# A gated long convolution with two routed experts, on one core: convolution in two blocks of 256 tokens, router in groups of two and six batches, x loaded once, the norm's scaling on ScalarE, and a new order of all jobs

### What is the reference?

```
xn  = layernorm(x)
uv  = silu(xn @ uv_w);  u, v = split(uv)              # 128 -> 256
s   = (u * T(v)) @ o_w                                # T: Toeplitz product over the 512 tokens, by channel
rw  = softmax(mean_tokens(xn) @ Wr + br)              # one routing per batch
two = top_k(rw, 2);  w = softmax of the two values
h   = gelu(xn @ W1[e] + b1[e]);  o = h @ W2[e] + b2[e]  # 128 -> 512 -> 128, for the two experts e
y   = xn + sum_e w[e] * o[e]
g   = silu(layernorm(y) * gamma + beta)
out = x + s * g
```

### Which lines change?

**The convolution** is done in two blocks of 256 tokens (NB = 2, H = 256) in place of one of 512, with a transform of half the size (KC is now 2, NC is gone). The filter is cut in three pieces: a block with itself, and each block with the other from either side. So A_sb holds three filters, and each block's transform is multiplied by two of them, for the two blocks of the output, and added into Y. transform(q) has 6 fast matmuls of 512 columns in place of 12 (again 8 calls); transform_back(b) has 8 plain matmuls of 128 columns in place of 8 of 256; products has 6 instructions (s = 0) or 8 (s = 1) on 1024 elements each in place of 6 on 512. lags has two more matmuls of 256 columns; filter_spectrum, in all, 8 of 128 and 16 of 256 in place of 32 of 128.

**The router** runs for batches 0 and 1, then for 2 to 7 (GROUPS). **x** has eight slots and is loaded once, all at the start. **The norm of y** is scaled by ScalarE (y_affine, four ACTIVATEs with a scale and a bias by token), for which POOL makes minus mean times root in two more instructions; DVE then has two instructions of 512 with gamma and beta. Three of eight batches of x are normalised on ScalarE too. DVE's first step of result is a job of its own (weight), and tanh has six places to write to. **The order** of all jobs is new: tables by tile for PE, ACT, DVE and POOL. Jobs of tile -2 stand ahead of hidden(0), those of -1 behind hidden(1). The spare matmuls are 10 in place of 22. The u and v projections of batches 0 and 1 stand ahead of hidden(0), those of 2 to 7 in a burst at tile 4, and they wait for all eight xT_lo. The Silu table is loaded first, then Gelu, Silu, Gelu: four loads in place of three.

```diff
+H = S // 2
+NB = S // H
+KC = H // P
+LC = H // P
+LAGS = 6
...
+GROUPS = [range(0, 2), range(2, B)]
+FIRST = GROUPS[1][0]
...
+PE_JOBS = by_tile({
+    ("product", 0): [-1.87, 1.01, 4.01, 4.12], ("bias", 0): [-1.86, 1.02],
+    ("spectrum", 0): [8.01, 8.02], ("forth", 0): [8.03, 11.01, 16.01, 21.01, 31.02, 40.01, 47.01, 53.01],
+    ("back", 0): [32.01, 33.01, 36.01, 36.03, 60.01, 62.01, 63.01, 63.04],
+    ("mixed", 0): [33.02, 36.02, 36.04, 39.01, 62.02, 63.03, 63.05, 63.06]})
+ACT_JOBS = by_tile({
...
+    ("lags", 0): [9.02], ("y_affine", 0): [10.02, 21.01, 30.01, 36.01, 46.01, 53.01, 62.02, 63.05],
+    ("gate", 0): [10.04, 28.01, 35.01, 36.03, 51.01, 57.01, 63.01, 63.07], ("filter", 0): [10.05, 10.06],
+    ("odd", 0): [34.02, 36.02, 38.01, 39.02, 62.01, 63.02, 63.04, 63.06]})
...
+    ("sum", 0): [7.03, 17.02, 26.01, 32.04, 42.01, 49.01, 60.01, 63.02],
+    ("norm", 0): [8.01, 25.02, 32.03, 33.03, 48.03, 54.01, 62.01, 63.05],
+    ("weight", 0): [8.02, 27.01, 33.02, 35.01, 50.01, 60.02, 62.02, 63.08],
+    ("products", 0): [8.03, 12.01, 18.01, 27.02, 39.01, 43.01, 50.02, 55.01],
+    ("conv", 0): [33.01, 35.02, 36.01, 38.01, 61.01, 62.03, 63.04, 63.06],
+    ("result", 0): [34.01, 36.02, 37.01, 41.01, 63.01, 63.03, 63.07, 63.09]})
...
-        NX = NR = 4
+        NX = B
...
+            for b in GROUPS[1]:
+                load_x(b)
+                if b == FIRST:
+                    for dst, src in ((b1_sb, b1), (b2_sb[:], b2)):
+                        sp.dma_start(dst, src).then_inc(late_in, 16)
...
+            def x_affine(b):
+
+                act_e.wait_ge(xn_done, b)
+                act_e.wait_ge(mr_done, b + 1)
+                if b >= 2:
+                    act_e.wait_ge(xT_ps, b - 1)
+                for t in range(NT):
+                    last = nc.scalar.activation(xn[:, b % 2, t], x_ring[:, b, t], ACT.Identity,
+                                                bias=mr[:, t, b:b + 1], scale=rstd[:, b, t:t + 1])
+                last.then_inc(xn_done, 1)
+
+            def y_affine(b):
+
+                act_e.wait_ge(ynmr_done, b + 1)
+                if b >= 2:
+                    act_e.wait_ge(weight_done, b - 1)
+                for t in range(NT):
+                    last = nc.scalar.activation(zb[:, b % 2, t], YT_PS[:, t * D:(t + 1) * D], ACT.Identity,
+                                                bias=ynmr[:, t:t + 1], scale=yrstd[:, t:t + 1])
+                last.then_inc(y_read, 1)
 
             def router_copies(g):
...
-            def inverse_root(out_r, var, n):
+            def inverse_root(out_r, var, mean, neg_mean, n):
                 step(nc.gpsimd.tensor_scalar(root[:, 0:n], var, EPS, None, ALU.add))
+                step(nc.gpsimd.tensor_scalar(neg_mean, mean, -1.0, None, ALU.mult))
...
+                lo = NB - 1 - s
+                a_re, a_im = (bcast(A_sb[:, kc, ri, lo:lo + NB].unsqueeze(2), [P, NB, GB, D]) for ri in range(2))
+                v_re, v_im = (bcast(V_RI[ri][:].rearrange("p (b d) -> p b d", b=GB).unsqueeze(1), [P, NB, GB, D])
+                              for ri in range(2))
+                y_re, y_im = Y[:, kc, 0], Y[:, kc, 1]
+                if q < KC * NB and s == 0:
+                    dve.wait_ge(A_done, 2 * (kc + 1))
+                if q == KC * NB:
+                    dve.wait_ge(eo_ps, GB)
                 if q >= 1:
                     dve.wait_ge(Y_done, q)
                 dve.wait_ge(vre_ps, q + 1)
-                nc.vector.tensor_tensor(prod[:, 0], v_re, a_re, ALU.mult)
-                nc.vector.tensor_tensor(prod[:, 1], v_re, a_im, ALU.mult).then_inc(vre_read, 1)
+                if s == 0:
+                    nc.vector.tensor_tensor(y_re, v_re, a_re, ALU.mult)
+                    nc.vector.tensor_tensor(y_im, v_re, a_im, ALU.mult).then_inc(vre_read, 1)
+                else:
+                    nc.vector.tensor_tensor(part[0], v_re, a_re, ALU.mult)
+                    nc.vector.tensor_tensor(part[1], v_re, a_im, ALU.mult).then_inc(vre_read, 1)
+                    dve.wait_ge(vre_read, q + 1)
+                    nc.vector.tensor_tensor(y_re, y_re, part[0], ALU.add)
+                    step(nc.vector.tensor_tensor(y_im, y_im, part[1], ALU.add))
                 dve.wait_ge(vim_ps, q + 1)
-                nc.vector.tensor_tensor(prod[:, 2], v_im, a_im, ALU.mult)
-                nc.vector.tensor_tensor(prod[:, 3], v_im, a_re, ALU.mult).then_inc(vim_read, 1)
+                nc.vector.tensor_tensor(part[0], v_im, a_im, ALU.mult)
+                nc.vector.tensor_tensor(part[1], v_im, a_re, ALU.mult).then_inc(vim_read, 1)
+                dve.wait_ge(vim_read, q + 1)
+                nc.vector.tensor_tensor(y_re, y_re, part[0], ALU.subtract)
+                nc.vector.tensor_tensor(y_im, y_im, part[1], ALU.add).then_inc(Y_done, 1)
 
...
                 dve.wait_ge(y_read, b + 1)
-                for t in range(NT):
-                    last = nc.vector.scalar_tensor_tensor(out=zb[:, b % 2, t], in0=zb[:, b % 2, t],
-                                                          scalar=yrstd[:, t:t + 1], in1=bet[:],
-                                                          op0=ALU.mult, op1=ALU.add)
-                last.then_inc(zg_done, 1)
+                step(nc.vector.tensor_tensor(zb[:, b % 2], zb[:, b % 2], bcast(gam[:].unsqueeze(1), [P, NT, D]),
+                                             ALU.mult))
+                nc.vector.tensor_tensor(zb[:, b % 2], zb[:, b % 2], bcast(bet[:].unsqueeze(1), [P, NT, D]),
+                                        ALU.add).then_inc(zg_done, 1)
+
+            def gate_weight(b):
+
+                dve.wait_ge(th_done, b + 1)
+                w = th_ring[b % NTH]
+                nc.vector.scalar_tensor_tensor(out=w, in0=w, scalar=1.0, in1=zb[:, b % 2],
+                                               op0=ALU.add, op1=ALU.mult).then_inc(weight_done, 1)
 
...
+                pe.wait_ge(xlo_done, b + 1 if b < FIRST else B)
+                if b == FIRST:
+                    pe.wait_ge(xmean_done, 2)
                 if b == 0:
-                    pe.wait_ge(xlo_done, B)
...
+                for cc in range(LC):
+                    nc.tensor.matmul(A_PS[2 * cc][:], act[:, cc * P:(cc + 1) * P],
+                                     ow_v[:, 0:4].rearrange("p q d -> p (q d)"), start=True, stop=True)
+                    last = nc.tensor.matmul(A_PS[1][:, cc * 2 * D:(cc + 1) * 2 * D], act[:, cc * P:(cc + 1) * P],
+                                            ow_v[:, 4:6].rearrange("p q d -> p (q d)"), start=True, stop=True)
...
-                    o = (kc % 2) * 2 * D + ri * D
+                    ps = A_PS[2 * kc + ri]
                     for lc in range(LC):
-                        last = nc.tensor.matmul(A_PS[kc // 2][:, o:o + D],
-                                                lag_sb[:, lc, ri, kc * P:(kc + 1) * P],
-                                                teto[:, lc % 2, 2 * (lc // 2) + ri],
-                                                start=(lc == 0), stop=(lc == LC - 1))
-                if kc == KC - 1:
-                    last.then_inc(A_ps, 1)
+                        nc.tensor.matmul(ps[:, 0:D], lag_sb[:, lc, ri, col], teto[:, lc, ri],
+                                         start=(lc == 0), stop=(lc == LC - 1))
+                    for near in range(2):
+                        for lc in range(LC):
+                            last = nc.tensor.matmul(ps[:, D:3 * D], lag_sb[:, lc, ri + 2 * near, col],
+                                                    teto[:, lc, 4 - 2 * near:6 - 2 * near].rearrange("p q d -> p (q d)"),
+                                                    start=(near == 0 and lc == 0),
+                                                    stop=(near == 1 and lc == LC - 1))
+                last.then_inc(A_ps, 1)
 
             def router_logits(g):
...
             warm(5)
             ones_router()
-            warm(6)
-            mean_rows(0)
-            warm(1)
-            mean_rows(1)
-            warm(1)
-            mean_rows(2)
-            transpose_x(0)
-            mean_rows(3)
-            router_logits(0)
-            warm(2)
-            router_hot(0)
-            warm(1)
-            router_bias(0)
-            warm(4)
-            router_picks(0)
...
-                    for c in range(NC):
-                        col = slice(kc * P, (kc + 1) * P)
-                        last = three(V_RI[ri][:], cs_hi[:, c, ri, col], cs_lo[:, c, ri, col],
-                                     pm_hi[:, ri, c].rearrange("p b d -> p (b d)"),
-                                     pm_lo[:, ri, c].rearrange("p b d -> p (b d)"),
-                                     start=(c == 0), stop=(c == NC - 1))
-                    last.then_inc(done, 1)
+                    three(V_RI[ri][:], cs_hi[:, ri, col], cs_lo[:, ri, col],
+                          pm_hi[:, ri, s].rearrange("p b d -> p (b d)"),
```

(10 more changed lines are left out.)

655 lines of the change are left out of this document (277 added, 378 removed), and 6 rows, old and new, of tables (ACT_JOBS, PE_JOBS).

### Where does the old version spend its time?

The page is one execution under the profiler, slowest core; times in us unless marked ns, Lnnn a source line. Parts: engine busy times, 40 slices in busy tenths (PEclk is TensorE's granted clock), DMA queues, the critical chain, the costliest instruction groups (busy, mean ns, idle before and its releaser), DMA issues.

```text
span 253.3 us, 3399 instructions
## 1 busy us (share of the span) xinstructions
PE 233.1 (92%) x1071; PEld 171.1 (68%) x1071; DVE 149.7 (59%) x467; ACT 103.6 (41%) x198; POOL 34.0 (13%) x53
## 2 busy tenths in 40 slices
PE   7989989799999999899999999999999999989823
PEld 6967546457666998479776777678776666756712
DVE  4655397735133436905465676877996786236484
ACT  1020757375274763961534233531334354223010
POOL 1830028211022002201000001001001001010100
PEclk9976999999599999999999999999999999999985
DMA  6143529723020750020342003200068100101002
GB/s 188 50 122 88 166 82 367 289 81 87 0 83 3 230 184 3 3 80 0 80 172 83 0 1 85 57 26 1 4 217 239 41 1 0 44 0 34 8 0 83
DMA packets 25154, 20.79 MB, mean 82 GB/s; under 512 B 1377, under 2 KB 22537, under 8 KB 24625
## 3 DMA queue, kind: packets, MB, share of 16 engines
q1 hardware_dynamic: 24608, 20.28, 25.9%
q10 hardware_dynamic: 528, 0.31, 0.6%
HBM read 18.48 MB, written 2.10 MB: 81 GB/s over the span
## 4 chain that ended last, share of the span: by engine, by line
PE 77%; DVE 8%; ACT 4%; issue 4%; DMA 4%; SPq 2%; POOLq 0%; ACTq 0%; POOL 0%; DVEq 0%
PE bank L1159 17%; PE bank L960 10%; PE bank L1191 10%; PE bank L961 9%; PE bank L962 9%; PE bank L957 6%; DMA w_raw<-in_L_ffn_W 4%; PE bank L1213 3%; PE bank L978 3%; PE bank L1058 3%; PE bank L1155 1%; PE bank L1092 1%; PE bank L1201 1%; ACT h_ring L523 1%; ACT yT L533 1%
## 5 line engine op out<-in xcount | busy, mean ns | idle before, releaser
L523 ACT ACTIVATE h_ring<-bank,b_sel 128x512 f32<-128x512 f32 x64 | 43.8, 688 | 60.7 <-PE bank L962 60.3
L1159 PE MATMUL bank<-h_ring,w_s 128*128 128x512 f32 x128 | 65.9, 599 | 0.0
L960 PE MATMUL bank<-xT_hi,w_hi 128*128 128x512 f32 x64 | 37.9, 593 | 1.7 <-ACT h_ring L523 1.6
L1191 PE MATMUL bank<-inv_sb,Y 128*128 128x256 f32 x128 | 29.0, 380 | 0.9 <-DVE conv L893 0.9
L1159 PEld LDWEIGHTS bank<-h_ring,w_s 128*128 128x128 f32 x128 | 24.4, 191 | 6.5 <-issue 1.0
L1191 PEld LDWEIGHTS bank<-inv_sb,Y 128*128 128x128 f32 x128 | 24.1, 190 | 6.4 <-issue 3.0
L961 PE MATMUL bank<-xT_lo,w_hi 128*128 128x512 f32 x64 | 25.7, 401 | 0.0
L962 PE MATMUL bank<-xT_hi,w_lo 128*128 128x512 f32 x64 | 25.7, 401 | 0.0
L610 POOL TENSOR_SCALAR root<-ymv 128x4 f32<-128x4 f32 x8 | 1.9, 238 | 132.8 <-DVE ymv L669 132.8
L960 PEld LDWEIGHTS bank<-xT_hi,w_hi 128*128 128x128 f32 x64 | 12.3, 193 | 10.3 <-issue 5.4
L957 PE MATMUL bank<-h_ring 128*128 128x256 f32 x44 | 16.0, 515 | 1.4 <-DVE h_ring L852 1.4
(11 more groups left out here) (160 smaller groups left out, 414.2 us busy)
## 6 DMA issues: line engine op xcount, KB each, us to landing
x_ring<-in_L_attn_x SPq DMA_DIRECT2D x16, 256.0 KB, 3.3
w_raw<-in_L_ffn_W SPq DMA_DIRECT2D x16, 256.0 KB, 3.0
w_s<-in_L_ffn_W SPq DMA_DIRECT2D x16, 256.0 KB, 3.1
Y<-table_lag SPq DMA_DIRECT2D x1, 2048.0 KB, 10.1
out_dram<-x_ring SPq DMA_DIRECT2D x8, 256.0 KB, 3.0
inv_sb<-table_upper SPq DMA_DIRECT2D x1, 1024.0 KB, 5.1
inv_sb<-table_lower SPq DMA_DIRECT2D x1, 1024.0 KB, 8.5
inv_sb<-table_inv SPq DMA_DIRECT2D x1, 1024.0 KB, 7.0
```

What stands on the lines that cost most here:

```text
L523: nc.scalar.activation(h_ring[:, n % NH], H_PS[n % 2][:], ACT.Gelu, bias=b1_sel[b // GA][:, c, j, b % GA:b % GA + 1]).then_inc(h_done, 1)
L960: nc.tensor.matmul(out_ps, w_hi, m_hi, start=start, stop=False)
L1159: nc.tensor.matmul(OUT_PS[:], w2_s[:, b % 2, j, c], h_ring[:, n % NH], start=False, stop=(i == HT - 1)).then_inc(w2_mm, 1)
L1191: last = nc.tensor.matmul(EO_PS[:, ri * S // 2:(ri + 1) * S // 2], Y[:, kc, ri, b % GB], inv_sb[:, kc, ri], start=(kc == 0), stop=(kc == K ...
```

### What were the times without the change?

| | us |
|---|---|
| three runs | 255.84, 256.00, 258.63 (median 256.0) |
| the profiled execution, its time | 255.08 |
| its span, first to last instruction | 253.3 |
| PE, PEld busy | 233.1 (92%), 171.1 |
| DVE busy | 149.7 (59%) |
| ACT, POOL busy | 103.6, 34.0 |
| mean granted clock of TensorE | 0.956 |

### Did it help?

The kernel now needs 6.9% less time.

| | before | after |
|---|---|---|
| median of the runs | 255.9 us | 239.4 us |
| profiled execution, its span | 255.08, 253.3 us | 239.84, 237.9 us |
| ratio to before | 1 | 0.931, 95% interval 0.921 to 0.941 |

Faster by 6.9%, and 6.4 us slower than the forecast of 233, inside its range. Times of different sections were taken at different moments; where a microsecond matters, stretches of two traces are compared and not medians.

The account below looks back on a forecast made before the run. The kernel is its PE queue, with waits at start and end. 68.4 + 140.3 + 1.1 + 4.5 + 1.5 + 3.5 + 10.8 = 230.1 us of span, giving a median of 233; range 226 to 243.

Parts of the forecast that it names:

- the sum: Total of all terms: span 230.1 us, median 233; as it stands 227 to 240, chance 0.62.
- rival (a): Tiles 0 to 4 and the burst's first part run at the lower clock: +6, so 238; chance 0.12.
- The change on PE: TensorE's work in transforms, back transforms, filter spectrum and lags: -21.8 us in all.
- The start: Up to the burst: DVE's queue, 39.9 us, plus 12 us of waits; burst begins at 55 (bounds 49 and 63).
- The spare matmuls at nothing: The 12 spare matmuls removed stood where PE waited anyway, so their removal changes nothing.
- The burst: Projections of six batches, 6 x 2.07, and 1.0 for the layers' small matmuls: 13.4 us, ending at 68.4.
- Waits behind the burst: PE's waits there: Gelu table 1.1, OUT_PS copies 4.5, lower clock 1.5, DVE's order 3.5 us.
- DVE 123 against PE 121: From the first product on, both queues are equally long, and where one waits the other is late.
- Rival (b): VectorE becomes the bound if 1024 elements cost 1.38 us: 237 to 243; chance 0.11.
- (d): y_affine in ScalarE's queue stops the gelus, then hidden, then PE: +33, so 266; chance 0.04.
- The end: From the last but one transform_back to the span's end: 17.5 us, 10.8 beyond the PE work of 6.7.
- The table load: ScalarE's added load before the first gelu, 1.28 us, costs nothing; by the skill's drain figure 234.4.

Follow-up runs that it names:

- s_mean: Changed kernel with one one-column matmul instead of four in mean_rows of batches 4 to 7; 232.8 us, ratio to before 0.921.
- s_spare: Changed kernel with seven spare matmuls of 224 columns put back into its start; 233.4 us, ratio to before 0.920.
- mid_y: s_spare with y_affine(3) and odd_part(1) ahead of gelu(36), gate_weight(3) behind conv(1); stretch behind the burst 159.6 us against 162.8.
- best1: s_spare with mid_y's reordering and batch 6's two W1 remainders moved behind products(4) on DVE; 229.7 us, ratio to before 0.900.
- early: Changed kernel with hidden(0) and hidden(1) ahead of the means of batches 4 to 7 in PE's order; 241.35 us, ratio to before 0.950.
- norm_dve: Changed kernel with y's norm back on VectorE, eight operations of 128 columns a batch, no y_affine; 253.2 us, ratio to before 0.995.

### Why was the prediction right, and where its steps failed?

The time, 239.4, lies in the range, and the direction and the main cause, less work on PE, are right. But it lies beyond the sum and near rival (a)'s 238: that it is inside the range is owed to the room left for a later burst.

- **The change on PE**, -21.8 us: as priced. In the chain of the changed kernel a transform_back takes 1.78 us, a mixed 0.89, a tile 1.55, and the whole spectrum 8.7. PE's queue behind the burst is busy for 144.2 us against 140.3; 1.2 of that is the last mixed at the lower clock (2.06), the rest is spread over matmuls behind waits.
- **The start**: the step that failed. "DVE must do all eight statistics ... I take 12 us of waits, so that the burst begins at 55" made VectorE the last there. It was TensorE: 27.4 of 27.6 us busy at the lower clock. The burst came at 60.95, 6 us late. The sum never added up PE's own queue of the start (two batches' projections, six batches' means, the router's small ones), and it had 1.5 us for the lower clock where that queue then ran at it for 27.6 us. Taking 5.2 us of one-column matmuls out (s_mean) and letting the clock stay up for 9 us more (s_spare) moved the burst by 6.5 and 5.6 us against the mean of the three traces with the old start; the rival with VectorE as the last expected it to stay.
- **Rival (a), the clock, +6 to 238**: the right mechanism and nearly the size (s_spare gives 6 back, and it still has a low stretch of 16.5 us), in the wrong place: tiles 0 to 4 ran mostly at the full clock, the low stretch was ahead of them. Its "against", that PE must be the last one there, was no obstacle, since PE was. Behind it the forecast cited the Trainium skill ("TensorE: Matmul & The Clock Gate", What's actually happening) for throttled being the default and activity lifting it. The runs agree in part: the clock fell behind sparse matmuls and waits. But in the changed kernel TensorE was busy for 27.4 of 27.6 us at 0.50, so there activity did not lift it for long.
- **The spare matmuls at nothing**: wrong in both directions. In the kernel before twelve of them cost 2.4 us; in the changed one seven of them give 6 back.
- **The burst**, 13.4: 14.73. Six times 2.07 is 12.4; what stands between, the network's small matmuls, was taken at 1.0 and is 2.3.
- **Waits behind the burst**: copies of OUT_PS 4.5, measured four waits of 4.0 us in all, so fewer and longer ones and in another place. The Gelu table 1.1, measured nothing: it is loaded at 75.68 and PE has no wait there. The lower clock 1.5: none in the burst, and far more ahead of it. DVE and ACT 3.5, measured 2.35 + 0.46 + 1.38 + 0.22 = 4.4. The place y_affine(3), norm(3), conv(1) at 2.5 was 2.35, and mid_y takes it away. The second one, W1's remainder of batch 6 ahead of products(4), was not foreseen.
- **DVE 123 against PE 121**: DVE was busy for 120.4 us from the first product on, as counted. That the two therefore bind one another is not shown: work more costs (+7.4), but work less gives nothing (-0.5), and with DVE as long as before, taking two waits out of the order gave 4 us (best1). A 1024-element operation took 1.22 us, 1.14 apart, as worked out from those of 256 and 512.
- **Rival (b)**, 1024 elements at 1.38: out, by those rows. **(d)**, y_affine stops the gelus: ScalarE waited 5.3 us for POOL in all, in three waits, and 4.1 of it at the end where no gelu is left. The forecast gave this part of the change no gain at all; it saw only "fewer elements in norm". Put back on VectorE with everything else in place it costs 15.5 us, about half of them for reading the bank too late.
- **The end**, 17.5: 17.8, with 8.1 of PE busy in place of 6.7 and 9.7 of waits in place of 10.8; two small misses that cancel.
- **The table load**: 1.28 us at 43.27, and the first gelu starts 0.02 behind its end. PE idle 0.71 there. No drain of 1.38 us as the Trainium skill ("ScalarE: Activation LUTs", What ACT_TABLE_LOAD costs) has it; the trace decides.

```profile
43.27 1.28 ACT L575 ACT_TABLE_LOAD   x1 [1.62 <-PE bank L969]
44.57 1.26 ACT L575 ACTIVATE h_ring<-bank,b_sel 128x512 f32<-128x512 f32 x2
```

What stays open: what s_spare and s_mean would give together; that was not tried. How best to bring the clock back in the start was not found: three arrangements were tried, one helped. Whether the norm on VectorE, placed ahead of the next transpose of y, would cost more than its work is open too.

### What carries over to other kernels?

Add up each engine's own queue for the start as for the middle, at the clock that the trace shows for that kind of work, before one engine is named as the last. In these traces the clock fell among one-column and other small matmuls and at waits, and then what stood in the queue cost up to twice as much; spare matmuls gained in waits with the clock still up, and lost in a queue. When the reading of a bank moves to another engine, look where it then stands in that engine's order: it must come ahead of the next job that fills the bank.

### What did the runs show of the hardware that was not expected?

- Dense matmuls at the lower clock did not always bring it back: two batches' projections from 15.63 to 23.7 us with hardly a gap ran at 0.50 in the changed kernel, and so did six matmuls of 512 columns over 2.8 us in early. In their old place the six had the full clock back about 2 us behind their start in the changed kernel and 3.0 in s_mean.
- The clock can differ between executions of the same instructions: between 54 and 57 us it was 0.50 in the changed kernel and 1.00 in norm_dve, whose start is the same.
- Waits of 3.5 to 5 us within dense work cost twice: once as idle time, and once as matmuls at the lower clock behind them (in norm_dve 8.0 us more idle and 7.5 us more busy for the same instructions).
- A one-column fp32 matmul of TensorE took about 0.23 us at the full clock (1.84 / 8) and 0.44 at the lower one (6.99 / 16), no less than one of 128 columns (0.223 at the full clock).
- ScalarE's ACTIVATE of 128 columns with a scale and a bias per token took 0.46 us, and the next one started 0.37 behind it, hardly less than one of 256 (0.47): four of them 1.50.
